# Order of TensorE's work in five attentions: the values' tiles behind every fourth piece, and both products of the maxima between the scores of a pair of heads

## The edit

In the opening, a tile of the values is projected behind every fourth piece (`HG` is 4) and no longer behind every third. In a step, both pieces of a pair of heads (`HALVES` is 2) are issued behind the pair's first score and none behind its second: the order of scores S and pieces M was S1 M S0 M, S3 M S2 M and is S1 M M S0, S3 M M S2. The products with the values and the transposes of the maxima stay where they were behind the scores.

```diff
                 take_piece(n)
-                if n % 3 == 2 and t < KT:
+                if n % HG == HG - 1 and t < KT:
                     project_v(t)
                     t += 1
...
                     order.append(j)
                     h += 1
-                    if n < len(stream):
+                    for _ in range(HALVES if k % 2 == 0 and n < len(stream) else 0):
                         take_piece(n)
                         n += 1
```

## The computation

```python
def attn(q, k, v):                       # per head: q (2048, 16), k and v (2048 or 1601, 16)
    w = softmax(q @ k.T / sqrt(16))      # the row maximum is subtracted from the scores
    return w @ v
```

## Where the time went without the edit

| what | value |
|---|---|
| median of three runs | 4400.55 us |
| profiled execution, its own time | 4393.13 us |
| its span | 4391.3 us |
| TensorE busy | 3958.3 us (90%) |
| VectorE busy | 3388.1 us (77%) |
| ScalarE busy | 2883.5 us (66%) |
| L943, reductions of the pieces: busy, idle ahead of them waiting for L785 | 2669.1 us, 125.9 us |
| L908, exponentials: busy, idle ahead of them waiting for L811 | 2327.0 us, 328.0 us |
| mean granted TensorE clock | 0.955 |

### Profiler output for the unedited kernel

How to read it: one execution, slowest core, us unless ns; L and a number is a source line. 1 busy time by engine, 2 the same in 40 slices (tenths; PEclk the granted TensorE clock), 3 DMA queues, 4 the chain that set the end, 5 groups by cost and what they waited for, 6 DMA issues and landing times. The chain is left out here.

```text
span 4391.3 us, 73220 instructions
## 1 busy us (share of the span) xinstructions
PE 3958.3 (90%) x28512; PEld 1942.5 (44%) x28512; DVE 3388.1 (77%) x5997; ACT 2883.5 (66%) x5460; POOL 245.6 (6%) x192
## 2 busy tenths in 40 slices
PE   5799999879999897999988999879999987999988
PEld 3333333433333483333346678733333343333347
DVE  5899999479999557999943324469999946999954
ACT  2388888528888633888852323318888861888864
POOL 2000000100000111000010000020000012000012
PEclk8899999979999998999998989979999997999999
DMA  5200000130000003000000010040000004000000
GB/s 176 94 13 13 9 13 9 45 110 13 17 13 13 24 25 112 17 13 14 13 12 30 1 41 1 11 145 9 13 13 12 10 20 136 13 13 16 14 16 29
DMA packets 79367, 143.90 MB, mean 33 GB/s; under 512 B 15629, under 2 KB 33614, under 8 KB 76715
## 3 DMA queue, kind: packets, MB, share of 16 engines
q1 hardware_dynamic: 71144, 119.66, 8.5%
q10 hardware_dynamic: 7878, 19.57, 1.6%
HBM read 94.90 MB, written 44.27 MB: 32 GB/s over the span
## 5 line engine op out<-in xcount | busy, mean ns | idle before, releaser
L943 DVE TENSOR_REDUCE at_mpart<-at_mxp 128x1 f32<-128x512 f32 (+1 forms) x4174 | 2669.1, 705 | 137.4 <-PE at_mxp L785 125.9
L908 ACT ACTIVATE at_probs<-at_scores 128x512 f32<-128x512 f32 (+1 forms) x4377 | 2327.0, 603 | 340.8 <-PE at_scores L811 328.0
L785 PE MATMUL at_mxp<-kst,qst 62*128 62x512 f32 x4352 | 1470.5, 451 | 98.9 <-PEq L474 60.1
L811 PE MATMUL at_scores<-qst,kst 64*128 64x512 f32 (+1 forms) x4377 | 1465.5, 436 | 0.4 <-ACT at_probs L908 0.4
L825 PE MATMUL at_acc<-at_probs,at_vst 128*32 128x256 f32 (+3 forms) x13320 | 1326.3, 470 | 141.6 <-ACT at_probs L908 117.2
L811 PEld LDWEIGHTS at_scores<-qst,kst 64*128 64x128 f32 (+1 forms) x4377 | 687.9, 184 | 970.0 <-ACT at_probs L908 851.4
L785 PEld LDWEIGHTS at_mxp<-kst,qst 62*128 62x128 f32 x4352 | 672.9, 190 | 178.6 <-DVE at_mpart L943 89.7
L825 PEld LDWEIGHTS at_acc<-at_probs,at_vst 128*32 128x32 f32 (+1 forms) x13320 | 264.4, 108 | 723.6 <-ACT at_probs L908 392.9
L1092 DVE RECIPROCAL op_rd<-op_po 128x16 f32<-128x16 f32 x80 | 18.7, 234 | 209.8 <-PE op_po L1045 209.5
L1786 DVE TENSOR_TENSOR ex_hid_low<-ctxT,ex_hid_high 128x512 fp32r<-128x512 f32 x56 | 38.7, 691 | 139.0 <-ACT ex_hid_high L1721 139.0
L890 ACT COPY at_vst<-at_scores 128x256 f32<-128x256 f32 (+1 forms) x71 | 26.5, 373 | 179.2 <-PE at_scores L835 179.2
(11 more groups left out here) (233 smaller groups left out, 3808.8 us busy)
## 6 DMA issues: line engine op xcount, KB each, us to landing
q_parts<-pj_parts SPq DMA_DIRECT2D x40, 512.0 KB, 3.9
qst<-q_parts SPq DMA_DIRECT2D x300, 64.0 KB
k_parts<-pj_parts SPq DMA_DIRECT2D x34, 512.0 KB, 3.3
qst<-q_parts SPq DMA_DIRECT2D x300, 32.0 KB
kst<-k_parts ACTq DMA_DIRECT2D x12, 400.2 KB
kst<-k_parts SPq DMA_DIRECT2D x12, 400.2 KB
kst<-k_parts ACTq DMA_DIRECT2D x8, 512.0 KB
kst<-k_parts SPq DMA_DIRECT2D x8, 512.0 KB
```

Of the source, the lines that this page charges most:

```text
L785: last = pe.matmul(mxp[:, n % 4, 0:width], qst[rows, u % QRING, i, qt * P:(qt + 1) * P], kst[rows, g, i, key:key + width], start=True, sto ...
L811: return pe.matmul(score_bank(h)[0:r, :], kst[rows, U % NG, j // 2, s * P:s * P + r], qst[rows, U % QRING, j // 2, :], start=True, stop=True)
L908: nc.scalar.activation(probs[0:r, G % 2, order[h], :], score_bank(h)[0:r, :], ACT.Exp, scale=1.0 / DH ** 0.5).then_inc(s_p.sem, 1)
L943: nc.vector.reduce_max(mpart[:, u % 2, e:e + step, i * QT + qt, part], mxp[:, n % 4:n % 4 + step, 0:whole[part][1]], AX).then_inc(s_mt.sem ...
```

## On the chip

Change in run time: +1.6%.

The changed kernel takes 4465.31 us (median of 4 runs, 4463.29 to 4467.58) beside 4395.18 us of the kernel before on the same chip. The ratio is 1.0158, with a 95% interval of 1.0137 to 1.0179: slower by 70 us, where 4363 us was forecast.

The account below looks back on a forecast made before the run. The prediction took VectorE, which reduces the pieces of the maxima's products, as the limit. From 4400.5 us it took 24 us for the opening and 13 us for the steady part: about 4363 us, range 4330 to 4398.

Parts of the forecast that it names:

- Both halves get the same matmuls in the same order, so nothing is added or removed.: Steady part: each half of TensorE's rows keeps its matmuls and their order, so the new order adds or removes nothing.
- VectorE should starve less over 1601 keys, 13 us.: Steady part, three attentions: second product no longer behind a score waiting for ScalarE; a fifth of 60 us idle, 13 us.
- Nothing is left to win over 2048 keys.: Steady part over 2048 keys: VectorE is already busy 198.79 of 200 us, so no gain was counted.
- The opening, "24 us": Opening of five attentions: tiles behind every fourth piece end VectorE's idle, 36 us; two thirds counted for half clock, 24 us.
- The shorter stretch of pieces alone: Opening, behind the last tile, clock at 0.50: shrinks from 34 to 18 pieces, may save a few us, not counted.
- The other side: Steps over 1601 keys: second score behind one more product, ScalarE runs dry, 0.1 us in 585 steps; 4435 us; slower 0.13.

## Looking back

### Why the prediction was wrong

**The main cause.** The changed order of the steps cost 119.6 us, because one product of the maxima in every two steps was moved ahead of the full product with the values (512 queries at once; in the other step of two it is made in two halves). All four of these kernels have the values' tiles behind every fourth piece: with only that one move made the kernel took 4463.8 us; with all other moves made and this one left out, 4347.6 us; with none of the moves, 4345.7 us; with all of them, which is the changed kernel, 4465.3 us. The values' tiles alone won 51 us against the kernel before, so the change as a whole is some 70 us slower.

**Why one move costs 0.2 us.** Scores and maxima's products use one half of TensorE's rows each, and in the trace two matmuls of different halves start together (a score and a product both at 400.16 us), the next of them 0.34 us later. The values' product takes all 128 rows. Before, six matmuls stood ahead of the full one, three in each half: 0.920 us on average. Now seven stand there, four of them in rows 64 to 127, and the fourth has no partner: 1.126 us. Between two half products stand four, two in each half: 0.665 us. So the one without a partner cost 0.206 us, not much less than a further pair (0.255 us). In its old place, behind the full product, the moved matmul shared its time with a score of the other half, and that stretch ended with ScalarE's exponential anyway; it stayed at 1.212 us with one matmul fewer. So 0.206 us were added in one place and nothing was taken off in the other. Between the first and last copies of the results lie 14 units with pieces in each of five attentions, 14 x (2 x 8 + 3 x 6.5) = 497 pairs of steps, so 102 us; measured 106.4 us. The Trainium skill, page "TensorE: Matmul & The Clock Gate", section "The mechanism", has matmuls of different row groups running concurrently; the common start at 400.16 us agrees.

**"Both halves get the same matmuls in the same order, so nothing is added or removed."** This is the step that failed: the prediction put the cost of the new order at nothing, and it was 119.6 us. The order within each half is the same, but the values' product occupies both halves and so cuts the stream into stretches; what counts is how many matmuls each half has in each stretch. One product crossed such a cut, and that was not looked at. It was to be seen in the kernel: in odd steps the full product is issued behind the third score and the products that go with it.

**"VectorE should starve less over 1601 keys, 13 us."** It did not: in the changed kernel its waits for pieces rose from 11.5 to 27.1 us (1010 to 1400 us). The forecast took the listed waits of scores for ScalarE (119.7 us) as time in which a product behind the score is held up. But these are waits of the scores' weight loads, and the matmuls of the scores hardly wait. The page before has both, over the whole kernel:

```profile
L811 PE MATMUL at_scores<-qst,kst 64*128 64x512 f32 (+1 forms) x4377 | 1465.5, 436 | 0.4 <-ACT at_probs L908 0.4
L811 PEld LDWEIGHTS at_scores<-qst,kst 64*128 64x128 f32 (+1 forms) x4377 | 687.9, 184 | 970.0 <-ACT at_probs L908 851.4
```

TensorE's matmuls were idle 0.4 us ahead of 4377 scores; in the timeline the loads were idle while a values' product ran (0.84 us before the load at 404.49 us, with the full product from 403.49 to 404.55). With three of the four pairs in two steps rearranged, and not the one with the full product behind it, VectorE's waits there were 11.9 us and no time was won (4347.6 against 4345.7 us).

**"Nothing is left to win over 2048 keys."** Right as far as it went: VectorE was busy 198.79 of 200 us. But a limit at 99% is no protection when TensorE is at 191 us beside it. Two steps took TensorE 4.90 us, and eight reductions, which start about 0.61 us apart, also 4.9 us; 0.2 us more on TensorE showed in full, 22.9 us in the first attention.

**The opening, "24 us".** The mechanism was right and the size too small. With the values' tiles behind every fourth piece alone, the kernel took 4345.7 us against 4396.9 us, 51 us less. The five openings, from the first piece to the first score, shrank by 49.3 us (265.4 to 216.1), and VectorE's waits for pieces in them by 42.2 us (77.9 to 35.7). The prediction had found 36 us and cut them to two thirds for the half clock. The cut was the wrong way, and the granted clock rose: over each of the five openings it was 0.66 to 0.80 and became 0.88 to 0.90. The first 20 us of the second attention's opening, first before, then with the values' tiles alone (the number ahead of the last two is the granted clock, the third pair of numbers is VectorE's busy time and instructions):

```profile
914.00:924.00 10.00, 9.99 (x23) 5.50 (x24) 4.81 (x4) 1.12 (x3) 3.33 (x1) 0.50 0.88 200
924.00:934.00 10.00, 10.00 (x30) 5.66 (x27) 5.42 (x5) 1.12 (x3) 0.00 (x0) 0.50 0.35 125
```
```profile
904.00:914.00 10.00, 9.18 (x38) 5.33 (x38) 8.14 (x8) 1.12 (x3) 3.38 (x1) 0.79 0.89 197
914.00:924.00 10.00, 8.69 (x36) 4.38 (x34) 9.73 (x9) 1.86 (x5) 0.00 (x0) 1.00 0.36 130
```

At the lower of the two levels TensorE was busy throughout and VectorE half of the time; at the full one VectorE was short of little. A stretch at clock c spends 2 x (1 - c) of itself at the lower level, so by estimate, from the lengths and mean clocks of the five openings, they held 136 us of it before and 48 us now. Why the clock rose earlier, and how much of the 49 us came of it, the runs do not separate. The shorter stretch of pieces alone, from which the prediction hoped for a few us more, is not shown to have given any: there, at 0.50 in the first attention, VectorE had been busy 9.80 of 10 us.

**The other side.** The prediction's case for a slower kernel, about 4435 us, had the sign and, by luck, the price per step (0.1 us) nearly right, but the cause wrong: it blamed every second score of a pair for coming behind one more product. Three such scores in two steps cost nothing measurable (4347.6 against 4345.7 us), and the loss came over 2048 keys as well, where that case had none.

### What to carry to other kernels

When matmuls in different halves of TensorE's rows run side by side, matmuls over all rows are cuts between stretches. Count, for each stretch, the matmuls in each half: in these traces the fuller half set the length (two and two 0.665 us, three and three 0.920, four and three 1.126; four and four was not run). Put a filler where its half is free or where the stretch ends in another engine's result anyway, here behind the full values' product. Moving one matmul across the cut cost 0.2 us each time and 119.6 us in all. Two changes in one diff can hide each other: the 51 us that the values' tiles won were covered by a loss more than twice as large.

### What the runs showed that was not expected

TensorE's busy time in a stretch of fixed length did not tell of the loss: it was 191.07 and 191.42 us of 200 us, with 1633 and 1563 matmuls started, as a matmul without a partner keeps TensorE busy too. The busy time of the whole kernel did tell of it: for the same 28512 matmuls it was 3920.3 us with the values' tiles alone and 4031.4 us in the changed kernel, 111.1 us more. So busy time has to be read beside the count of matmuls.

A transposition over all rows is a cut like the values' product: where a product of the maxima stood alone between the two, the stretch took 1.818 us and not 1.398.
